# Two score visits and two value visits of TensorE per job become one of each

### Which function is being tuned?

```python
xn = layernorm(x)
s = causal_attention(xn) + bo           # 16 heads of 8, all 512 tokens
for i in range(6):                      # x = xn at the start
    x = attn(shift_tokens(x)) + x       # 16 heads of 64, below
    x = ffn(shift_tokens(x)) + x        # layernorm, W1, a * gelu(gate), W2
return x_in + s * silu(x)

# attn: q, k are l2-normalised per head, scaled and rotated; windows of 32 queries
# see 64 keys: their own window and the one before
sim = jnp.einsum('bhwie,bhwje->bhwij', bq, bk2) * 8
sim = jnp.where(mask, -big, sim)
out = jnp.einsum('bhwij,bhwje->bhwie', jax.nn.softmax(sim, -1), bv2)
```

### What was edited?

All four windows of a job are scored in one visit, and all values are computed in one visit. Both fill the whole two banks of `so`, first with scores, then with values: the next job's scores wait until this job's values are copied out. The maximum, shift, exponential, row sum and reciprocal take one instruction each over 1024 columns where there were two over 512. The multiplication on POOL and the turns of p stay in two units, in another layout of p (two slots of 1024 instead of four of 512). The mask tile gets two more 64-column blocks. The order lists of all engines are new; the one of TensorE is shown, those of the others and waits renumbered from units to jobs are left out.

```diff
-PERIOD = 18.48
+PERIOD = 16.044
...
     "pe": [
-        ("g_most", 8, 33.801), ("g_first", 8, 34.050), ("g_second", 8, 36.143), ("g_most", 9, 36.197),
-        ("g_first", 9, 39.643), ("g_second", 9, 45.946), ("g_most", 10, 50.925), ("g_first", 10, 56.545),
-        ("g_second", 10, 59.087), ("g_most", 11, 60.105), ("g_first", 11, 65.123), ("g_second", 11, 68.356),
-        ("g_most", 12, 68.973), ("g_first", 12, 71.624), ("proj", 0, 73.680), ("g_second", 12, 75.809),
-        ("g_most", 13, 76.561), ("proj", 1, 76.636), ("g_first", 13, 77.074), ("g_second", 13, 77.270),
-        ("proj", 2, 79.984), ("g_most", 14, 80.927), ("proj", 3, 80.933), ("g_first", 14, 82.695),
-        ("g_second", 14, 83.133), ("g_most", 15, 85.485), ("proj", 4, 88.522), ("g_first", 15, 89.194),
-        ("proj", 5, 91.935), ("turn", 0, 92.428), ("g_second", 15, 92.927), ("turn", 1, 95.760),
-        ("turn", 2, 99.244), ("g_most", 16, 99.282), ("g_first", 16, 100.790), ("turn", 3, 101.155),
-        ("g_second", 16, 101.262), ("g_end", 0, 104.258), ("score", 0, 104.554), ("score", 1, 109.366),
-        ("turnp", 0, 111.219), ("pv", 0, 114.576), ("turnp", 1, 117.139), ("pv", 1, 118.150),
-        ("wo", 0, 125.085), ("mean", 0, 128.643), ("wide", 0, 136.018), ("up", 0, 140.346),
-        ("down", 0, 146.031),
+        ("g_most", 8, -135.655), ("g_first", 8, -96.296), ("g_second", 8, -42.166), ("g_most", 9, -29.390),
+        ("g_first", 9, -10.704), ("g_second", 9, -9.812), ("g_most", 10, -5.251), ("g_first", 10, 11.426),
+        ("g_second", 10, 18.437), ("g_most", 11, 21.328), ("g_first", 11, 28.796), ("g_second", 11, 35.320),
+        ("g_most", 12, 39.538), ("g_first", 12, 65.851), ("g_most", 13, 66.273), ("g_second", 12, 132.473),
+        ("proj", 0, 160.313), ("proj", 1, 161.523), ("g_first", 13, 166.203), ("proj", 2, 166.386),
+        ("g_second", 13, 167.318), ("proj", 3, 167.764), ("g_most", 14, 168.085), ("g_first", 14, 170.318),
+        ("proj", 4, 171.411), ("g_second", 14, 172.230), ("g_most", 15, 173.002), ("g_first", 15, 173.111),
+        ("g_second", 15, 173.174), ("g_most", 16, 174.257), ("turn", 0, 174.513), ("proj", 5, 176.142),
+        ("turn", 1, 176.469), ("g_first", 16, 177.660), ("turn", 2, 178.084), ("g_second", 16, 180.934),
+        ("g_end", 0, 184.413), ("turn", 3, 184.471), ("score", 0, 186.832), ("turnp", 0, 196.231),
+        ("turnp", 1, 199.504), ("pv", 0, 202.381), ("wo", 0, 206.765), ("mean", 0, 209.661),
+        ("wide", 0, 216.980), ("up", 0, 218.486), ("down", 0, 223.127),
...
-F_PAIRS, RING = 4, 4
+F_PAIRS, RING = 4, 2
...
-        p = sb("p", [128, RING, 512])
-        nmax = sb("nmax", [128, RING, 8])
-        psums = sb("psums", [128, RING, 8])
-        rinv = sb("rinv", [128, RING, 8])
+        p = sb("p", [128, RING, 2, UNITS, 256])
+        nmax = sb("nmax", [128, RING, 2, 4 * UNITS])
+        psums = sb("psums", [128, RING, 2, 4 * UNITS])
+        rinv = sb("rinv", [128, RING, 2, 4 * UNITS])
...
-        sc, ob = so[:, :, 0:256], so[:, :, 256:512]
...
                 elif kind == "sum":
-                    U = UNITS * n + i
-                    pool.wait_ge(ri_ready, U + 1)
-                    p3 = p[:, U % RING, :].rearrange("p (i k) -> p i k", i=8)
-                    nc.gpsimd.tensor_tensor(p3, p3, rinv[:, U % RING, :].unsqueeze(2).broadcast_to([128, 8, 2 * W]),
-                                            ALU.mult).then_inc(pn_ready, 1)
+
+                    pool.wait_ge(ri_ready, n + 1)
+                    p4 = p[:, n % RING, :, i, :].rearrange("p b (i k) -> p b i k", k=2 * W)
+                    scale = rinv[:, n % RING, :, 4 * i:4 * i + 4].unsqueeze(3).broadcast_to([128, 2, 4, 2 * W])
+                    nc.gpsimd.tensor_tensor(p4, p4, scale, ALU.mult).then_inc(pn_ready, 1)
...
                 elif kind == "score":
-                    U = UNITS * n + i
                     tables(EXP_LN)
-                    act.wait_ge(shifted_ready, U + 1)
-                    nc.scalar.activation(p[:, U % RING, :], p[:, U % RING, :], ACT.Exp).then_inc(p_ready, 1)
+                    act.wait_ge(shifted_ready, n + 1)
+                    whole = p[:, n % RING, :, :, :].rearrange("p b u k -> p (b u k)")
+                    nc.scalar.activation(whole, whole, ACT.Exp).then_inc(p_ready, 1)
                 elif kind == "turnp":
-                    U = UNITS * n + i
-                    act.wait_ge(tp_ready, U + 1)
-
-                    act.wait_ge(pv_ready, past(U - 1))
-                    nc.scalar.copy(pT[:, U % 2, :, :, :].rearrange("p b c q -> p (b c q)"), tp[:, 0, :]).then_inc(pt_ready, 1)
+                    act.wait_ge(tp_ready, UNITS * n + i + 1)
+
+                    act.wait_ge(pv_ready, n)
+                    nc.scalar.copy(pT[:, i, :, :, :].rearrange("p b c q -> p (b c q)"), tp[:, 0, :]).then_inc(pt_ready, 1)
                 elif kind == "pv":
-                    act.wait_ge(pv_ready, UNITS * n + i + 1)
+                    act.wait_ge(pv_ready, n + 1)
                     act.wait_ge(y_ready, past(n - 1))
-                    nc.scalar.copy(oT[:, n % 2, :, :, i, :], ob.rearrange("p w (i q) -> p i w q", q=W)).then_inc(o_ready, 1)
+                    nc.scalar.copy(oT[:, n % 2, :, :, :, :].rearrange("p i w u q -> p w i (u q)"),
+                                   so.rearrange("p w (i x) -> p w i x", i=PAIRS)).then_inc(o_ready, 1)
...
                 elif kind == "score":
-                    U = UNITS * n + i
-                    s4 = sc.rearrange("p b (i k) -> p b i k", k=2 * W)
-                    p4 = p[:, U % RING, :].rearrange("p (b i k) -> p b i k", b=2, k=2 * W)
-                    most = nmax[:, U % RING, :].rearrange("p (b i) -> p b i", b=2)
-                    dve.wait_ge(sc_ready, U + 1)
-                    nc.vector.reduce_max(most, s4, AX.X, negate=True).then_inc(mx_ready, 1)
-
-                    dve.wait_ge(tp_ready, past(U - RING + 1))
-                    dve.wait_ge(mx_ready, U + 1)
-                    nc.vector.tensor_tensor(p4, s4, most.unsqueeze(3).broadcast_to([128, 2, 4, 2 * W]),
-                                            ALU.add).then_inc(shifted_ready, 1)
+                    s4 = so.rearrange("p b (i k) -> p b i k", k=2 * W)
+                    p4 = p[:, n % RING, :, :, :].rearrange("p b u (i k) -> p b (u i) k", k=2 * W)
+                    most = nmax[:, n % RING, :, :]
+                    if i == 0:
+                        dve.wait_ge(sc_ready, n + 1)
+                        nc.vector.reduce_max(most, s4, AX.X, negate=True).then_inc(mx_ready, 1)
+                    else:
+
+                        dve.wait_ge(tp_ready, past(UNITS * (n - RING + 1)))
+                        dve.wait_ge(mx_ready, n + 1)
+                        nc.vector.tensor_tensor(p4, s4, most.unsqueeze(3).broadcast_to([128, 2, 4 * UNITS, 2 * W]),
+                                                ALU.add).then_inc(shifted_ready, 1)
                 elif kind == "sum":
-                    U = UNITS * n + i
-                    dve.wait_ge(p_ready, U + 1)
-                    nc.vector.reduce_sum(psums[:, U % RING, :], p[:, U % RING, :].rearrange("p (i k) -> p i k", i=8),
-                                         AX.X).then_inc(sum_ready, 1)
-                    dve.wait_ge(sum_ready, U + 1)
-                    dve.wait_ge(pn_ready, past(U - RING + 1))
-                    nc.vector.reciprocal(rinv[:, U % RING, :], psums[:, U % RING, :]).then_inc(ri_ready, 1)
+                    if i == 0:
+                        dve.wait_ge(p_ready, n + 1)
+                        nc.vector.reduce_sum(psums[:, n % RING, :, :], p[:, n % RING, :, :, :].rearrange("p b u (i k) -> p b (u i) k", k=2 * W),
+                                             AX.X).then_inc(sum_ready, 1)
+                    else:
+                        dve.wait_ge(sum_ready, n + 1)
+                        dve.wait_ge(pn_ready, past(UNITS * (n - RING + 1)))
+                        nc.vector.reciprocal(rinv[:, n % RING, :, :], psums[:, n % RING, :, :]).then_inc(ri_ready, 1)
...
                 elif kind == "score":
-                    pe.wait_ge(shifted_ready, UNITS * n + i)
+                    pe.wait_ge(shifted_ready, n)
                     pe.wait_ge(o_ready, valued)
                     pe.wait_ge(turn_out, 4 * n + 4)
                     if t:
                         pe.wait_ge(tail_ready, (TT - 1) * l + t)
-                    if n == 0 and i == 0:
+                    if n == 0:
                         pe.wait_ge(f_exp_ready, 32)
                         pe.wait_ge(f_q2_ready, 16)
                         pe.wait_ge(f_oF_ready, TT)
-                    first = 0 if t == 0 and i == 0 else 1
+                    first = 1 if t else 0
                     tiles = [(r, c) for c in range(4) for r in range(2)]
                     for r, c in tiles:
                         half = slice(64 * r, 64 * r + 64)
-                        mm(sc[32 * c:32 * c + 32, r, :], ident_b[half, 64 * r:64 * r + 32],
```

(91 more changed lines are left out.)

33 lines of the change are left out of this document (14 added, 19 removed).

### What did one profiled run look like?

How to read it: one execution, slowest core, us unless ns; L and a number is a source line. 1 busy time by engine, 2 the same in 40 slices (tenths; PEclk the granted TensorE clock), 3 DMA queues, 4 the chain that set the end, 5 groups by cost and what they waited for, 6 DMA issues and landing times.

```text
span 533.2 us, 22527 instructions; the slowest of 8 cores (521.6 to 533.2 us)
## 1 busy us (share of the span) xinstructions
PE 491.7 (92%) x9374; PEld 361.1 (68%) x9374; DVE 395.5 (74%) x715; ACT 347.8 (65%) x668; POOL 321.1 (60%) x357
## 2 busy tenths in 40 slices
PE   0989899987999999999999999998999999999874
PEld 0457666545677777777777777776677777777772
DVE  4334434656689888899888988888888998889433
ACT  1335433535478777787777877787678787777743
POOL 2001321864786687866878668786586867867310
PEclk9989977979899999999999999999999999999976
DMA  7600000105101411024210242102421021210100
GB/s 188 221 2 1 4 2 1 31 1 208 44 3 42 160 43 43 3 82 162 83 42 5 80 161 84 43 11 73 161 81 30 21 81 33 81 33 15 42 2 20
DMA packets 8467, 32.30 MB, mean 61 GB/s; under 512 B 1264, under 2 KB 2672, under 8 KB 7600
## 3 DMA queue, kind: packets, MB, share of 16 engines
q1 hardware_dynamic: 8368, 30.87, 18.1%
HBM read 18.80 MB, written 0.26 MB: 36 GB/s over the span
## 4 chain that ended last, share of the span: by engine, by line
PE 88%; ACT 3%; issue 3%; DVE 2%; DMA 2%; SPq 1%; POOL 0%; POOLq 0%; ACTq 0%; DVEq 0%
PE front L939 24%; PE so L1006 10%; PE tp L1015 8%; PE tq L951 8%; PE front L1038 6%; PE so L977 6%; PE so L845 4%; PE tp L988 4%; PE front L1046 3%; PE so L970 2%; PE front L1026 2%; PE front L800 2%; DMA bo<-in_bo 2%; PE tp L861 1%; PE front L816 1%
## 5 line engine op out<-in xcount | busy, mean ns | idle before, releaser
L939 PE MATMUL front<-wattn,x 128*128 128x512 f32 x288 | 148.2, 609 | 0.0
L383 POOL TENSOR_TENSOR rots<-rots,rn 128x512 f32<-128x512 f32 x96 | 100.0, 1042 | 42.3 <-DVE rn L690 42.3
L666 DVE TENSOR_TENSOR rots<-front,ltable 128x1024 f32<-128x1024 f32 x96 | 115.2, 1219 | 12.9 <-PE tq L951 5.9
L375 POOL TENSOR_TENSOR rots<-rots 128x512 f32<-128x512 f32 x96 | 121.5, 1273 | 0.0
L503 ACT ACTIVATE sq<-front 128x512 f32<-128x512 f32 x96 | 57.3, 597 | 21.1 <-PE front L939 21.0
L1006 PEld LDWEIGHTS so<-pT,vbuf 64*64 64x64 f32 x3072 | 50.9, 137 | 27.9 <-ACT pT L533 23.1
L395 POOL TENSOR_TENSOR p<-p,rinv 128x512 f32<-128x512 f32 x48 | 50.0, 1042 | 28.6 <-DVE rinv L716 28.6
L951 PEld LDWEIGHTS tq<-ident,rots 128*128 128x128 f32 x384 | 43.9, 141 | 29.9 <-issue 17.5
L1006 PE MATMUL so<-pT,vbuf 64*64 64x32 f32 x3072 | 56.5, 222 | 6.2 <-issue 4.0
L405 ACT ACT_TABLE_LOAD x47 | 60.3, 1283 | 1.6 <-PEq L1128 0.8
L951 PE MATMUL tq<-ident,rots 128*128 128x128 f32 x384 | 59.6, 278 | 1.1 <-ACT qT L522 1.0
(11 more groups left out here) (129 smaller groups left out, 794.3 us busy)
## 6 DMA issues: line engine op xcount, KB each, us to landing
wattn<-in_wattn SPq DMA_DIRECT2D x6, 1664.0 KB, 8.2
vbuf<-vbuf SPq DMA_DIRECT2D x24, 384.0 KB, 3.5
wffn<-in_wffn SPq DMA_DIRECT2D x6, 537.5 KB, 6.4
wattn<-in_wattn SPq DMA_DIRECT2D x6, 512.0 KB, 5.0
vbuf<-vbuf SPq DMA_DIRECT2D x18, 128.0 KB, 3.5
vbuf<-in_mask SPq DMA_DIRECT2D x1, 608.0 KB, 7.3
table<-in_table SPq DMA_DIRECT2D x1, 512.0 KB, 15.6
xtok<-in_x SPq DMA_DIRECT2D x1, 256.0 KB, 3.7
```

What stands on the lines that cost most here:

```text
L375: nc.gpsimd.tensor_tensor(own, own, other, ALU.add).then_inc(added, 1)
L383: nc.gpsimd.tensor_tensor(r3, r3, rn[:, n % 2, at:at + H // 2].unsqueeze(2).broadcast_to([128, H // 2, DH]), ALU.mult).then_inc(normed, 1)
L666: nc.vector.tensor_tensor(rots[:, qk::2, part].rearrange("p k (h d) -> p k h d", d=DH), src.unsqueeze(1).broadcast_to([128, 2, H // 2, DH] ...
L939: mm(pj[:, i % 2, :], x[:, 128 * t:128 * t + 128], wattn[:, l % 2, 512 * i:512 * i + 512], start=True, stop=True).then_inc(proj_ready, 1)
```

### How long did it take before?

| | |
|---|---|
| time, median of 3 runs | 534.24 us (532.53 to 539.4) |
| span of the profiled execution (core 6) | 533.2 us; cores 521.6 to 533.2 |
| PE / DVE / ACT / POOL busy | 92% / 74% / 65% / 60% |
| mean granted clock of TensorE, core 6 | 0.956 |
| chain of work that ended last | PE 88%, ACT 3%, issue 3%, DVE 2%, DMA 2% |

### What was predicted before the run?

The prediction took TensorE alone to bound the steady stage. From 534.2 us it took off 9 us for saved switches and added 2 us for waits and the last job: about 527 us, range 518 to 536 us.

### Did it help?

Run time went up by 8.9%.

The changed kernel takes 579.79 us (median, 579.41 to 584.99); the kernel before, timed beside it, 533.62 us. The ratio is 1.0886, 95% interval 1.0837 to 1.0934: 8 to 9% slower, about 46 us. The span of the profiled execution is 577.7 us (core 0; cores 567.1 to 577.7).

A forecast was written before the change was run, and what follows sets the result against it.

The forecast's parts named there:

- the matmuls and their columns stay the same: TensorE, score and value visits: merging leaves its matmul work unchanged, so only fewer switches between small and full tiles save time.
- Switches saved: TensorE, around score and value visits: one exit of each kind less per job saves 0.38 us, 24 x 0.38 = 9 us.
- nothing but TensorE bounds the steady stage: Steady stage: TensorE is busy 97.5 to 100 of 100 us, VectorE has 10 us and more to spare.
- The longer softmax is covered by other jobs in the steady stage: Softmax over 1024 columns: its longer latency is hidden by other jobs in the steady stage, but not in the last job.
- 1 us for small waits: Shared banks of scores and values: the next job's scores wait behind the copy of the values; 1 us added.
- 1 to 2 us for the last job: Last job: no other job covers the longer softmax latency there, costing 1 to 2 us.
- The strongest way to the other side: Value copy or both units' probabilities 0.9 us late per job: TensorE idles 22 us, about 547 us; no chance of its own.

The follow-up runs named there:

- the thinned kernel: The changed kernel with half of the small matmuls in its score and value visits replaced by two wide ones per visit; 532.37 us, 0.9949 of the kernel before.

### Why was the prediction wrong?

I forecast 527 us, in a range of 518 to 536 us, with a chance of 0.10 for slower by over 2%; the kernel takes 579.8 us beside 533.6 us before, a ratio of 1.089.

**Main cause: TensorE runs out of instructions.** The change puts the value visit, the up matmuls and the score visit in one row of 552 short instructions in 5.2 us. Instructions reach TensorE in blocks of 256, one ahead, and in a program with small matmuls and nothing else that used the DMA engines a block came only every 3.6 us, while TensorE ran it in 2.0 us. So it stops inside visits, up to 3.4 us at a time in the profiled core. With half of the small matmuls of both visits replaced by a few wide ones of about the same duration, and every wait, bank, merged step and list of the change kept, the kernel took 532.4 us instead of 579.8 us, and the idle time at block borders in jobs 1 to 20 fell from 25.0 to 3.5 us. The same replacement in the kernel before took 532.2 us beside 534.6 us, so it explains 5 us at most by the interval of the ratio.

**The step that failed: the matmuls and their columns stay the same, so only the switches between small and full tiles count.** Columns and matmuls did stay the same; I counted TensorE's load in them alone and put the delivery of their instructions at nothing, without a reason. In its place the runs showed 22 us of additional halts and about 10 us of lower clock in jobs 1 to 20, which took 33.6 us more. The trace of the kernel before had a hint: a value visit of 64 matmuls in 1.06 us is 128 instructions, 8 ns each. It also had a few such halts already, 2.8 us from 140 to 475 us, which I passed over.

**Switches saved, 0.38 us per job, 9 us in all: hardly arrived.** A job without a halt lasts 16.42 us at best, and up to 16.69 us, where the kernel before has 16.53: a gain of 0.11 us at most. TensorE does get free, but spends it waiting: the four projection matmuls take 2.10 us (230.99 to 233.09) where they took 1.72. When the first projection was moved behind a turn to fill that wait, in the thinned kernel, the time stayed at 532.4 us and the wait reappeared ahead of the matmul that needs VectorE's residual sum. That sum now stands behind the merged softmax steps, 1.23 + 1.22 + 1.06 + 1.22 us. By the traces this ring (scores, softmax, residual sum, TensorE's work up to the next scores), not TensorE alone, sets the undisturbed job. If so, the premise that nothing but TensorE bounds the steady stage held for the kernel before and not for the one after; that part was argued, not taken apart.

**The longer softmax is covered by other jobs in the steady stage: half right.** It costs nothing against before, since the thinned kernel is no slower (532.4 us beside 534.6 us), but the saving on the switches does not show either.

**1 us for small waits, 1 to 2 us for the last job: too small, and beside the point.** The sum took 2 us for terms that add up to 2 to 3 us. With the visits thinned, and so nearly without halts, the stretch from job 21 to the end took 44.2 us where the kernel before had 41.3, about 3 us more. What no term stood for were the halts, and the clock behind them: during or right after a long halt TensorE was granted 1.2 GHz instead of 2.4 for some us, and twelve up matmuls then took 2.91 us instead of 1.57.

**The strongest way to the other side, about 547 us through late copies or probabilities: wrong in kind.** Where no halt falls, the scores start right behind the up matmuls (225.41 us, with the last up matmul recorded at 225.10 and 0.38 us long); the copy of the values is in time. The way that came about was not on my list. The Trainium skill, page "Runtime: NRT & Kernel Launch", section "Instruction fetch mechanics", states that each engine gets its program in blocks of 256 instructions while it executes the block before; the trace agrees, with 16.4 KB per transfer and halts a multiple of 256 records apart, to within one record. It also calls the cost mostly hidden, which holds for the kernel before (2.8 us) and not for this one (25.3 us).

### What carries over to other kernels?

Before you merge visits of small matmuls, count instructions and divide by time: weight loads count too, and these fp32 matmuls ran in two passes (32 calls, 64 matmuls in the trace), each with its own load. Where some 500 of them stand in 5 us, look for idle time put down to "issue" inside a run of equal matmuls, at the same place modulo 256. Spread such visits between long matmuls: about 3.6 us per 256 instructions was the least without other traffic; in this kernel, where a block ended in a halt, border to border took 4.0 us as a median, and 4.7 to 8.4 us while weights came by DMA. Two halves of a value visit whose starts were 2.7 us apart brought only 3.5 us of the 46. Keeping large DMA loads out of the dense stretch suggests itself, but was not tried here. A merged step also lengthens every ring that it is part of: what TensorE saves is only time if no such ring is as long as the job.

### What did the runs show of the hardware?

- A block of 256 instructions of TensorE took about 3.6 us to follow the one before when demand was steady at full clock in a program with no other traffic (3.69 us per 260; 3.5 to 3.8 us per 256 on the eight cores), and the first two such bursts passed from what lay ready. At one block per 3.85 us nothing halted. On average that is ample: a job of the kernel after has 338 matmuls and 337 weight loads, under three blocks in 16.4 us. It is the dense stretch that outruns it.
- The transfer of a block took 0.9 to 1.6 us, and a halt ended 2.2 to 2.9 us after its start (profiled core). It started late where the DMA engines were full. Of the halts of over 2.5 us on the eight cores (160 to 530 us) 21 of 22 had weights coming by DMA from the border to the transfer's start, at a DMA share of 0.9 and more. The other halts without such traffic were of up to 2.5 us. Whether moving the load of weights shortens the long ones was not tried.
- A halt can cost twice. In five of jobs 1 to 20 the clock fell to half during or right after a halt of 2.0 to 3.3 us and stayed there for 3.4 to 6.8 us by the records of the granted clock. Halts of 2.0 us (to 189.67 us) and 2.2 us (to 285.53 us) brought no fall.
